# A graph attention layer: own rows kept on chip, edge sums as the output times itself, own-row scalings on ScalarE

### Which function is being tuned?

```python
h = x @ W                                   # every node also gets a loop to itself
a_src, a_dst = h @ att_src, h @ att_dst
e = leaky_relu(a_src[src] + a_dst[dst], 0.2)
m = segment_max(e, dst);  ex = exp(e - m[dst])
alpha = ex / segment_sum(ex, dst)[dst]
out = segment_sum(alpha[:, None] * h[src], dst) + bias
mean, var = out.mean(axis=0), out.var(axis=0)
y = relu((out - mean) * rsqrt(var + 1e-5) * gamma + beta)
```

### What does the change do?

The own rows of all 100 tiles are loaded once, in five transfers of 20 tiles, into one buffer that stays for both passes. The second pass has no loads. ScalarE scales all four own tiles of a chunk, and squares nothing. The reciprocal of the softmax's denominator is multiplied by the representative flag, so that rows that are not representatives come out as zero. The sums over edges are taken from the result alone: the result tile, as the weights, is multiplied by two columns of ones and by itself; the diagonal of the second product holds the sums of squares. Both sums go into the batch norm as two more products there, where two additions stood. The edge products of a chunk follow its result with a lag of two turns of the loop, not three.

```diff
-        own = s.ring("own", 4, (P, TILES, P))
+        own = s.sb("own", [P, ECOLS, P])
+        ones = s.sb("ones", [P, 2])
...
             def _(sp):
+                for k in range(5):
+                    part = 5 * TILES
+                    rows = dram.x2h[NPAD + k * part * P:NPAD + (k + 1) * part * P, P:2 * P]
+                    sp.dma_start(own[:, k * part:(k + 1) * part, :], rows.rearrange("(t p) d -> p t d", p=P))\
+                      .then_inc(own_loaded[k], 16)
                 for c in range(CHUNKS):
-                    if c >= 4:
-                        sp.wait_ge(logits, c - 3)
-                    sp.dma_start(own[c % 4][:, :, :], chunk_rows(c)).then_inc(own_loaded[c % 4], 16)
-                for c in range(CHUNKS + 1):
-                    if c < CHUNKS:
...
-                        sp.dma_start(own[c % 4][:, :, :], chunk_rows(c)).then_inc(own_loaded[c % 4], 16)
-                    if c > 0:
-                        sp.wait_ge(out_done, c)
-                        sp.dma_start(chunk_rows(c - 1), as_tiles(chunk(c - 1))).then_inc(stored[(c - 1) % 4], 16)
+                    sp.wait_ge(out_done, c + 1)
+                    sp.dma_start(chunk_rows(c), as_tiles(chunk(c))).then_inc(stored[c % 4], 16)
...
-                    if i >= 3:
-                        c = i - 3
+                    if i >= 2:
+                        c = i - 2
                         pe.wait_ge(out_done, c + 1)
-                        pe.wait_ge(sq_done, c + 1)
...
-                            chosen = sh.is_rep[:, t:t + 1].to_broadcast([P, P])
-                            pe.matmul(tile(bE1, 0), chosen, tile(hs, t), start=first, stop=final)
-                            last = pe.matmul(tile(bE2, 0), chosen, tile(sq[c % 2], j), start=first, stop=final)
+                            pe.matmul(bE1[:, 0:2], tile(hs, t), ones[:, :], start=first, stop=final)
+                            last = pe.matmul(tile(bE2, 0), tile(hs, t), tile(hs, t), start=first, stop=final)
...
+                    if i >= 2:
+                        act.wait_ge(out_done, i - 1)
+                    for j in range(TILES):
+                        t = i * TILES + j
+                        last = act.activation(tile(mine[i % 2], j), own[:, t, :], ACT.Copy, scale=cols[:, 1, t:t + 1])
+                    last.then_inc(mine_a, 1)
                     if i >= 2:
-                        c = i - 2
-                        act.wait_ge(out_done, c + 1)
-                        if c >= 2:
-                            act.wait_ge(totalled, c - 1)
-                        act.activation(sq[c % 2][:, :], chunk(c), ACT.Square).then_inc(sq_done, 1)
...
+                link(ve.tensor_tensor(rden[:, :], rden[:, :], rep[:, :], ALU.mult))
...
-                        for j in range(2, TILES):
-                            t = i * TILES + j
-                            last = ve.tensor_scalar(tile(mine[i % 2], j), own[i % 4][:, j, :], cols[:, 1, t:t + 1], None,
-                                                    ALU.mult)
-                        last.then_inc(mine_b, 1)
```

More of the change, by code:

```diff
@@ L1272, in edge_gat_phase @@
         cols = s.sb("cols", [P, 3, N])
-        scaled, sums, mine, sq = (s.ring(n, 2) for n in ("scaled", "sums", "mine", "sq"))
+        scaled, sums, mine = (s.ring(n, 2) for n in ("scaled", "sums", "mine"))
+        gram = s.sb("gram", [P, P])
         bRow, bSmall, bCol, bS, bN, bE1, bE2 = (s.bank(n) for n in ("Row", "Small", "Col", "S", "N", "E1", "E2"))
-        landed, own_loaded, stored = s.sems("landed", CHUNKS), s.sems("ownld", 4), s.sems("st", 4)
+        landed, own_loaded, stored = s.sems("landed", CHUNKS), s.sems("ownld", 5), s.sems("st", 4)
         ids_loaded, rows_set = s.sem("ids_loaded"), s.sem("rows_set")
@@ L1282, in edge_gat_phase @@
                                "sum_part_T", "sum_chained", "sum_carry", "weights", "weights_T", "cols_done"))
-        scaled_done, mine_a, mine_b, src_T, summed, sum_T, out_done, sq_done, totalled, total_kept = (
-            s.sem(n) for n in ("scaled_done", "mine_a", "mine_b", "src_T", "summed", "sum_T", "out_done", "sq_done",
-                               "totalled", "total_kept"))
+        scaled_done, mine_a, src_T, summed, sum_T, out_done, ones_set, totalled = (
+            s.sem(n) for n in ("scaled_done", "mine_a", "src_T", "summed", "sum_T", "out_done", "ones_set",
+                               "totalled"))
         def chunk_rows(c):
@@ L1312, in _ @@
                       .then_inc(ids_loaded, 16)
-                for c in range(CHUNKS):
-                    if c >= 4:
-                        sp.wait_ge(logits, c - 3)
-                    sp.dma_start(own[c % 4][:, :, :], chunk_rows(c)).then_inc(own_loaded[c % 4], 16)
-                first = [len(range(k, CHUNKS, 4)) for k in range(4)]
-                for c in range(CHUNKS + 1):
-                    if c < CHUNKS:
[L1320 to L1324, removed]
-                        sp.dma_start(own[c % 4][:, :, :], chunk_rows(c)).then_inc(own_loaded[c % 4], 16)
-                    if c > 0:
-                        sp.wait_ge(out_done, c)
-                        sp.dma_start(chunk_rows(c - 1), as_tiles(chunk(c - 1))).then_inc(stored[(c - 1) % 4], 16)
+                for k in range(5):
[3 more added lines that the diff above has]
+                      .then_inc(own_loaded[k], 16)
+                for c in range(CHUNKS):
+                    sp.wait_ge(out_done, c + 1)
+                    sp.dma_start(chunk_rows(c), as_tiles(chunk(c))).then_inc(stored[c % 4], 16)
                 for k in range(4):
-                    sp.wait_ge(stored[k], 16 * first[k])
+                    sp.wait_ge(stored[k], 16 * len(range(k, CHUNKS, 4)))
             @block.tensor
@@ L1369, in _ @@
                 last.then_inc(weights_T, 1)
-                for i in range(CHUNKS + 3):
+                for i in range(CHUNKS + 2):
                     if i < CHUNKS:
@@ L1382, in _ @@
                         transpose4(pe, bN, sums[c % 2], sh.ident[:, :]).then_inc(sum_T, 1)
-                    if i >= 3:
-                        c = i - 3
+                    if i >= 2:
+                        c = i - 2
                         pe.wait_ge(out_done, c + 1)
-                        pe.wait_ge(sq_done, c + 1)
+                        if c == 0:
+                            pe.wait_ge(ones_set, 1)
                         for j in range(TILES):
@@ L1400, in _ @@
                 act.wait_ge(cols_done, 1)
[L1401 to L1405, removed]
-                            t = i * TILES + j
[L1407 to L1416, removed]
-                    if i >= 2:
-                        c = i - 2
-                        act.wait_ge(out_done, c + 1)
-                        if c >= 2:
-                            act.wait_ge(totalled, c - 1)
-                        act.activation(sq[c % 2][:, :], chunk(c), ACT.Square).then_inc(sq_done, 1)
+                for i in range(CHUNKS):
+                    if i >= 2:
+                        act.wait_ge(src_T, i - 1)
+                    for j in range(TILES):
+                        t = i * TILES + j
+                        last = act.activation(tile(scaled[i % 2], j), tile(hs, t), ACT.Copy, scale=cols[:, 0, t:t + 1])
+                    last.then_inc(scaled_done, 1)
+                    if i >= 2:
+                        act.wait_ge(out_done, i - 1)
+                    for j in range(TILES):
+                        t = i * TILES + j
+                        last = act.activation(tile(mine[i % 2], j), own[:, t, :], ACT.Copy, scale=cols[:, 1, t:t + 1])
+                    last.then_inc(mine_a, 1)
             @block.vector
@@ L1439, in _ @@
                 link(ve.memset(one[:, :], 1.0))
+                ve.memset(ones[:, :], 1.0).then_inc(ones_set, 1)
                 for k, edge, value in ((0, N, 0.0), (1, 0, -BIG), (2, N, -BIG), (3, 0, 0.0)):
@@ L1447, in _ @@
                     ve.wait_ge(landed[c], 16 * TILES)
-                    ve.wait_ge(own_loaded[c % 4], 16 * (c // 4 + 1))
+                    if c % 5 == 0:
+                        ve.wait_ge(own_loaded[c // 5], 16)
                     if c > 0:
@@ L1452, in _ @@
                         t = c * TILES + j
-                        for k, rows in enumerate((tile(hs, t), own[c % 4][:, j, :], own[c % 4][:, j, :])):
+                        for k, rows in enumerate((tile(hs, t), own[:, t, :], own[:, t, :])):
                             last = ve.scalar_tensor_tensor(out=junk[:, 3 * j + k, :], in0=rows, scalar=1.0,
@@ L1524, in _ @@
                                               ALU.mult, ALU.add).then_inc(summed, 1)
-                        ve.wait_ge(own_loaded[i % 4], 16 * (len(range(i % 4, CHUNKS, 4)) + i // 4 + 1))
-                        if i >= 2:
-                            ve.wait_ge(out_done, i - 1)
-                        for j in range(2, TILES):
-                            t = i * TILES + j
```

(19 more changed lines are left out.)

### What does the profiler show before the change?

One profiled execution on the slowest core, in us unless ns is written; L12 is line 12 of the kernel. 1 busy time (PEld: TensorE's weight loads), 2 busy tenths in 40 slices (PEclk: granted clock), 3 DMA queues, 4 the chain that ended last, 5 costly groups with the idle time before them and its releaser, 6 DMA issues. The chain is left out here.

```text
span 3446.3 us, 63842 instructions
## 1 busy us (share of the span) xinstructions
PE 2531.6 (73%) x15918; PEld 1973.7 (57%) x15918; DVE 2678.2 (78%) x10737; ACT 1717.6 (50%) x3705; POOL 1890.3 (55%) x2910
## 2 busy tenths in 40 slices
PE   0007999999999693336602649999999999999992
PEld 0004777777777572225401637777766777777772
DVE  5107888888888777989755569998988999999971
ACT  0004666666666471224401426666666766666662
POOL 0656555555554125557273046675756665545886
PEclk9999999999999895569855869999999999999996
DMA  3005666666666565635442322232322322233210
GB/s 116 1 4 157 210 214 215 212 214 214 213 213 198 152 183 136 157 110 165 133 112 67 102 94 89 94 104 89 97 96 90 99 86 92 76 98 93 91 47 21
DMA packets 390315, 427.07 MB, mean 124 GB/s; under 512 B 65473, under 2 KB 295264, under 8 KB 389691
## 3 DMA queue, kind: packets, MB, share of 16 engines
q1 hardware_dynamic: 356476, 372.89, 34.3%
q0 software_dynamic: 33600, 51.40, 6.0%
HBM read 231.01 MB, written 194.54 MB: 123 GB/s over the span
## 5 line engine op out<-in xcount | busy, mean ns | idle before, releaser
L1898 ACT ACTIVATE bk_g<-bk_G,sh_f_b_less 128x512 f32<-128x512 f32 x492 | 338.5, 688 | 384.8 <-PE bk_G L1838 376.7
L146 PE MATMUL bk_O<-sh_mats,bk_g 128*128 128x128 f32 x3936 | 523.9, 276 | 0.0
L146 PEld LDWEIGHTS bk_O<-sh_mats,bk_g 128*128 128x128 f32 x3936 | 483.4, 193 | 0.0
L1838 PE MATMUL bk_G<-bk_tT,sh_mats 128*128 128x512 f32 x984 | 470.0, 606 | 0.3 <-ACT bk_g L1898 0.3
L1641 POOL TENSOR_TENSOR bk_rstd<-bk_chain_v,bk_power 128x16 f32<-128x16 f32 x132 | 404.1, 3062 | 10.3
L1838 PEld LDWEIGHTS bk_G<-bk_tT,sh_mats 128*128 128x128 f32 x984 | 163.5, 189 | 232.2 <-ACT bk_g L1898 161.0
L735 ACT ACTIVATE fr_x2h<-fr_pre,fr_norm_result 128x128 f32<-128x128 f32 x392 | 161.5, 482 | 228.0 <-DVE fr_norm_result L264 228.0
L649 PE MATMUL fr_Ma<-fr_xfm,sh_mats 128*128 128x512 f32 x196 | 111.6, 652 | 221.8 <-DMA fr_xfm<-in_x_fm 219.9
L1629 POOL TENSOR_TENSOR bk_chain_d<-bk_stats 128x16 f32<-128x16 f32 x132 | 32.4, 246 | 361.6 <-DVE bk_stats L1652 360.7
L202 DVE BATCH_NORM_STATS2 fr_stats<-fr_pre 128x6 f32<-128x128 f32 x784 | 219.5, 288 | 0.0
L1867 ACT ACTIVATE bk_x<-bk_x4p,bk_shift,bk_rstd 128x128 f32<-128x128 f32 x492 | 202.0, 491 | 34.6 <-POOL bk_shift L1643 34.6
(11 more groups left out here) (374 smaller groups left out, 7606.3 us busy)
## 6 DMA issues: line engine op xcount, KB each, us to landing
bk_xh<-x2h SPq DMA_DIRECT2D x123, 512.0 KB, 3.8
x2h<-fr_x2h SPq DMA_DIRECT2D x98, 512.0 KB, 3.8
fr_xfm<-in_x_fm SPq DMA_DIRECT2D x98, 256.0 KB, 3.7
fr_xin<-in_x SPq DMA_DIRECT2D x98, 256.0 KB, 5.0
h<-fr_h SPq DMA_DIRECT2D x98, 256.0 KB, 4.6
x<-fr_x SPq DMA_DIRECT2D x98, 256.0 KB, 2.1
out<-bk_x SPq DMA_DIRECT2D x98, 256.0 KB, 2.3
x_ends<-fr_x_ends SPq DMA_DIRECT2D x100, 128.0 KB, 4.4
```

What stands on the lines that cost most here:

```text
L146: last = pe.matmul(tile(out, j), tile(operand, j), matrix, start=(n == 0), stop=(n == len(pairs) - 1))
L1838: pe.matmul(bG[k % BANKS][:, :], mat["F1" + "abcd"[k]], tT[it.slot][:, :], start=True, stop=True).then_inc(q["mmg"], 1)
L1898: act.activation(g[k][it.slot][:, :], bG[k % BANKS][:, :], ACT.Gelu, bias=sh.f1_b_less[:, k:k + 1]).then_inc(q["gelu"], 1)
```

### How long did it take before?

| what | us |
|---|---|
| median of three runs | 3450.28 |
| the profiled execution, its own time | 3448.0 |
| its span in the trace | 3446.3 |
| attention, first pass: first gather issued to last dot product done | 1720.5 to 1851.7 |
| attention, second pass: first scaling to last edge product done | 1869.6 to 2001.4 |
| TensorE busy, whole span | 2531.6 (73%) |
| VectorE busy, whole span | 2678.2 (78%) |
| ScalarE busy, whole span | 1717.6 (50%) |

### What was predicted before the run?

It took the second pass to be bound by the own-row load between results; 44 us from 3.3 us a chunk, about 2 us from the shorter lag, less some 0.3 for the multiplication, gave 3404 us, range 3393 to 3421.

### What happened to the run time?

New time over old: 0.9843, so faster.

The kernel takes 3394.72 us (median of four runs, 3392.21 to 3398.57) where the kernel before takes 3449.08 us: a ratio of 0.9843, 95% interval 0.9826 to 0.9860, or 54 us less. The profiled execution took 3395.33 us, its span is 3393.6 us. One slip in the description of the kernel before has to be mended first: on the sync queue the load for chunk c+1 stands behind the store of chunk c-1, not c-2.

The account below looks back on a forecast made before the run.

Parts of the forecast that it names:

- The main cause: Second pass: each result releases its store, then the next own-row load, which the next result awaits; 24 turns, 123 us.
- The next bound: Second pass, load gone: ScalarE's loop of scalings, transposes, scan and result takes 5.9 us per two chunks, 2.95 a chunk.
- The term that was mis-sized: Second pass: a chunk takes 3.3 us instead of 5.14, saving 24 x (5.14 - 3.3), 44 us.
- the products with two columns: Second pass, TensorE: half the edge products shrink from 128 columns but keep weight loads; TensorE needs 2.45 to 3.6 us.
- TensorE's work: Second pass: TensorE busy 3.6 us a chunk at granted clock 0.83, transposes 1.3 and edge products 2.3.
- The strongest way to slower: Second pass: TensorE at half clock, two-column products cost as full ones; 5.5 us a chunk, 3458 us; slower chance 0.02.
- The shorter tail: End of the second pass: the shorter lag of the edge products saves about 2 us.
- the additional multiplication: The extra multiplication, by the representative flag, costs some 0.3 us.
- the batch norm's exchange: Batch norm: products traded for additions, near zero effect.
- The first pass: First pass should not move: GpSimd gathers every 1.25 us, and VectorE catches up if the first big load lands late.

### Why was the prediction right, and where a size was off?

**The main cause.** The forecast was 3404 us, and that a chunk was paced by a transfer: its result let the store and then the next own-row load go, and the next result waited for that load. This was the measured cause. Before, engines waited 46 times, 84.4 us in all, for own rows; with nothing changed but the own rows kept on chip, the kernel took 3402.05 us; with all loads kept and only sent two to three chunks ahead of their use, it took 3403.01 us, against 3451.82 us for the kernel before beside them. Both shorten first to last result from 121.0 us to 71 to 73 us, and the full change has 71.4 us there; with the load put back in its old place in the full change, that stretch is 121.4 us again and the kernel takes 3444.9 us. Some 48 to 50 of the 54 us are the place of one load, behind a store on the same queue that waits for a result.

**The next bound.** A loop over two chunks through ScalarE was named: result, own scalings, source scalings, transposes, scan, result, 5.9 us or 2.95 a chunk. The trace shows that chain at 5.53 us, 2.77 a chunk, and ScalarE waiting for the result 22 times (13.4 us).

**The term that was mis-sized.** The forecast took 3.3 us a chunk, on the ground that TensorE needs 2.45 to 3.6 us. Measured over all turns it is (71.4 - 0.8) / 24 = 2.94 us, where 0.8 us is the offset between the first and the last tile of a chunk: 24 x (3.3 - 2.94) = 8.6 us less, of which 3.1 us are given back because the turn before was 5.01 us, (121.0 - 0.8) / 24, and not 5.14. So 5.5 us of the 9.3 us by which the time, 3394.72 us, lies below the forecast come from this term. Another 3.0 us lie in the stage behind the batch norm, whose code the change leaves alone, and stay unexplained.

Two errors of opposite sign make up the size, and that they partly cancel was luck. First, the products with two columns were thought to be perhaps cheaper than those with 128, which was to shorten the turn. They are not. Each product is two instructions, each with its load of weights. Weight loads of the edge products in the timeline, before and after, at the full clock:

```profile
1910.08 0.30 PEld L1391 LDWEIGHTS e_E<-g_gat_own,sh_is_rep 128*128 128x128 f32 x2
...
1910.31 0.30 PEld L1392 LDWEIGHTS e_E<-e_sq,sh_is_rep 128*128 128x128 f32 x2
...
1910.53 0.30 PEld L1391 LDWEIGHTS e_E<-g_gat_own,sh_is_rep 128*128 128x128 f32 x2
```

```profile
1893.47 0.30 PEld L1385 LDWEIGHTS e_E<-e_ones,g_gat_own 128*128 128x128 f32 x2
...
1893.69 0.30 PEld L1386 LDWEIGHTS e_E<-g_gat_own 128*128 128x128 f32 x2
...
1893.92 0.30 PEld L1385 LDWEIGHTS e_E<-e_ones,g_gat_own 128*128 128x128 f32 x2
```

Each product takes 0.22 us from one start to the next, with two columns or with 128: what the two have in common is the load of 128 columns of weights, and in these streams it sets the pace. The eight products of a chunk take 1.79 us (1893.47 to 1895.26), and with 0.87 us for the transposes (1892.60 to 1893.47) TensorE needs 2.66 us a chunk. The Trainium skill, "TensorE: Matmul & The Clock Gate", section "LDWEIGHTS (loading the stationary operand)", says that a weight load's time goes by its columns, columns / 1.2 in ns; for the two loads of a product that is an estimate of 0.213 us, and the trace agrees at the full clock with 0.22. At half clock the trace has 0.43 us, and there the measurement decides:

```profile
1880.16 0.55 PEld L1385 LDWEIGHTS e_E<-e_ones,g_gat_own 128*128 128x128 f32 x2
...
1880.60 0.55 PEld L1386 LDWEIGHTS e_E<-g_gat_own 128*128 128x128 f32 x2
...
1881.02 0.55 PEld L1385 LDWEIGHTS e_E<-e_ones,g_gat_own 128*128 128x128 f32 x2
```

Second, TensorE's work was counted too high, and by more. The 3.6 us were busy time, read at a granted clock of 0.83: 1.3 us for transposes, which take 0.87 from start to start when they follow one another, and 2.3 us for products, which take 1.79 at the full clock. With the load gone, TensorE is busy throughout from 1892 on and is granted 1.00, with the new products and equally with the old ones. Only the first 20 us run at 0.52, where three turns of 5.3, 5.1 and 3.3 us cost about 5.4 us against 2.77.

**The strongest way to slower.** It was TensorE at half clock with two-column products as dear as full ones. Both halves are real: the price is the same, and at half clock a chunk takes 5.1 us, as much as the loop through the load did. It did not come about because, after the slow start, the loop ran at the full clock. With the new products alone, and the load still in its place, the clock was 0.63 and the kernel took 3458.33 us, 0.2% slower. There, however, the longer stretch (126.9 us) was the loop through the load again: four of its loads were used 4.5 to 4.6 us after they went out, and not 3.0 to 3.2.

**The small terms.** The shorter tail was forecast at 2 us and measured at 2.3 (18.6 to 16.3 us), with the additional multiplication and the batch norm's exchange inside the measured +0.1 and this tail. The first pass stayed as forecast, 149.1 to 149.2 us. A further 3.0 us lie in the stage behind, where nothing was forecast.

**What stays open.** ScalarE's loop binds (2.77 us a chunk; TensorE's weight loads wait for the scaled source rows, 0.16 us in two chunks), but TensorE with 2.66 us lies so close that cutting this loop alone could give about 0.1 us a chunk at most, an estimate from the two figures; that was not tried. Nor was the new division of the scalings tried alone. And no run holds the clock fixed: the three kernels without the load in the loop were granted 1.00 after their start, the three with it 0.63 to 0.84. Before, this did not set the turn, since TensorE was busy 36.84 of 53 us and its weight loads waited 43.7 us of the second pass for scaled source rows; but how much of the gain would be left without the full clock is not shown.

### What carries over to other kernels?

Before keeping data on chip to save a second load, look at where the load stands on its queue: one load behind a store that waits for a result puts store, issue and landing into every turn, and reordering the queue alone bought 49 us here, nearly all that the full change did. After such a latency is gone, price TensorE at both clock levels, because one chunk's work was 2.66 us at the full clock and 5.1 us at half, and the second is no better than the latency that was removed. Fewer columns saved nothing here, where every product loads 128 columns of weights: 0.22 us with two columns as with 128.

### What did the runs show that was not expected?

- The new products, put into the kernel before alone, went with a lower granted clock, 0.63 and not 0.84 in the same stretch (1893 to 1946 us). The two columns, the shorter lag and the missing squares came together there, and no run parts them. First to last result rose from 121.0 to 126.9 us, of which 5.8 us are four own-row loads that came 1.45 us later than the others; why they did is not shown either.
- Once the clock was full, the full change took 5.53 us for two chunks and the kernel with nothing but the own rows kept on chip 5.85 us. The full change lost this again in its start, where the granted clock was 0.52 and the other's 0.64 to 0.67.
- The stage behind the batch norm took 1427.0 to 1427.9 us in the three kernels with the new products (the full change, the same with the load put back, the products alone) and 1430.6 to 1431.6 us in the three with the old ones, one profile each. The code of that stage is the same in all six. This was not followed up and stays unexplained.
- Five loads of 20 tiles landed in 12.1 to 16.3 us each, beside the gathers, without moving the end of the first pass. VectorE's first dot product stood 10.2 us behind the first gather (1733.1) and not 7.8 (1728.3), and it caught up.
